# Graph attention on 128 samples: the first eight normalised inputs and the last six probability tiles are transposed on TensorE

### What does this kernel compute?

```python
h = jnp.maximum(_layernorm(x, axis=-1), 0.0)          # x: (128, 128, 384) float32
q = _heads(h @ Wq + bq); k = _heads(h @ Wk + bk); v = _heads(h @ Wv + bv)   # 6 heads of 64
scores = jnp.einsum('bhqd,bhkd->bhqk', q, k) / np.sqrt(64)
bias = jnp.where(adj, 0.0, -9e15)[:, None]            # adj: (128, 128, 128) bool
probs = jax.nn.softmax(scores + bias, axis=-1)
ctx = jnp.einsum('bhqk,bhkd->bhqd', probs, v)         # then heads side by side: (128, 128, 384)
return x + ctx @ Wf + bf
```

### Which lines change?

Transposes on TensorE replace the block transposes and the DMA round trips of the first eight samples' `h` (`BY_PE_FIRST`) and of the last six samples' probabilities (`BY_PE = 122`, so samples 122 to 127); their results go to PSUM (`ps_ctx` for `h`, `ps_qk` for probabilities, which is free of projections by then). ScalarE and VectorE read the high and low parts of `h` straight from PSUM, and each copies half of a turned probability tile. Each engine has its own order for the prologue and for the last steps. The weights are loaded and split in another order, the zeros of the second group of keys are written by GpSimd instead of VectorE and ScalarE, masks are made in the prologue, and in the first steps the scores stand ahead of the next query and key tiles. The loop itself does the same work in the same places.

```diff
-    SPLIT_HI_AT = (START + 4, START + 4, START + 5, START + 6)
-    SPLIT_LO_AT = (START + 5, START + 5, START + 6, START + 7)
-    ZERO_AT = START + 7
+    BY_PE_FIRST = 2 * GROUP
+    EARLY = -GROUP - 1
     END = B + LAG_C
+    TAIL = B - GROUP - 1
+    BY_PE = TAIL - 1
...
-        def zero_k(eng, group, e):
-            to = k_zeros(group, e)
-            ones_and_zeros = ident[k_rows(e), None, :].broadcast_to([D, to.shape[1], P])
-            if e == 0:
-                eng.tensor_scalar(to, ones_and_zeros, 0.0, None, ALU.mult).then_inc(k_zeroed, 1)
-            else:
-                eng.activation(to, ones_and_zeros, ACT.Copy, scale=0.0).then_inc(k_zeroed, 1)
...
+        def by_pe(it, s):
+            return isinstance(it, int) and BY_PE <= s < B
+        def p_half(s, half):
+        def p_half(s, half):
+            return pT[:, s % 2, :, half * HALF:(half + 1) * HALF, :].rearrange("p i h n -> p h i n")
+        def p_bank(half):
+            return ps_qk[half][:, 0:HALF * P].rearrange("p (h i n) -> p h i n", h=HALF, i=Q)
...
             def turn_h_out(it, s):
-                if not inside(it, s):
-                    return
-                read, made = [held(sp, v) for v in (pairs(it, s, 16), count(it, s, plus=1))]
+                if not inside(it, s) or s < BY_PE_FIRST:
+                    return
...
             def turn_h_in(it, s):
-                if not inside(it, s):
-                    return
-                split, out_there = [held(sp, v) for v in (pairs(it, s), pairs(it, s, 16 * Q, 16 * Q))]
...
             def turn_out(it, s):
-                if not inside(it, s):
+                if not inside(it, s) or by_pe(it, s):
...
             def turn_in(it, s):
-                if not inside(it, s):
+                if not inside(it, s) or by_pe(it, s):
...
                 if isinstance(it, int) and s == START + 1:
                     load_w(W_Q)
-                    load_w(W_K)
...
                 if isinstance(it, int) and s == START + 3:
-                    load_w(W_V)
+                    load_w(W_K)
                 if isinstance(it, int) and s == START + 5:
...
+                    load_w(W_V)
+                if isinstance(it, int) and s == START + 7:
                     load_w(W_F)
...
+            def zero_k_late(e):
+                to = k_zeros(1, e)
+                pool.tensor_scalar(to, some_values(e, to.shape[1]), 0.0, None, ALU.mult).then_inc(k_zeroed[1], 1)
+                pool.wait_ge(k_zeroed[1], e + 1)
+            def pass_on(s):
+                pool.wait_ge(hT_first, s + 2)
+                pool.sem_inc(hT_split)
...
-                if not inside(it, s):
-                    return
-                wait(pool, hT_hi_ready, pairs(it, s, plus=1))
+                if not inside(it, s) or s < BY_PE_FIRST:
...
-                if isinstance(it, int) and s + LEAD_M < GROUP:
+                if s < 0:
                     norm_factors(it, s + LEAD_M)
+                    make_mask(it, s + 2)
+                    if s == EARLY:
+                        pool.wait_ge(norm_ready, BY_PE_FIRST)
+                        zero_k_late(0)
+                        zero_k_late(1)
+                        for first in range(0, BY_PE_FIRST, 2):
+                            pass_on(first)
+                    return
                 add_bf(it, s - LAG_F)
...
-                if not isinstance(it, int) or s + LEAD_M >= GROUP:
-                    norm_factors(it, s + LEAD_M)
+                norm_factors(it, s + LEAD_M)
...
                     return
-                wait(act, h_blocks_ready, count(it, s, plus=-1))
+                if s < BY_PE_FIRST + 2:
+                    wait(act, hT_ready, s - 1)
+                else:
+                    wait(act, h_blocks_ready, count(it, s, plus=-1 - BY_PE_FIRST))
...
+            def split_w(i):
+                act.wait_ge(w_loaded[i], 16)
+                act.activation(w_hi[:, i, :, :], w_raw[:, i, :, :], ACT.Copy).then_inc(w_hi_ready, 1)
+            def hT_first_to_hi(s):
+                act.wait_ge(hT_ready, s + 1)
+                act.activation(hT_hi[:, :, s, :], ps_ctx[s % 2][:, 0:H].rearrange("p (c n) -> p c n", c=C),
+                               ACT.Copy).then_inc(hT_first_hi, 1)
...
+                if not inside(it, s) or s < BY_PE_FIRST:
...
                 wait(act, v_ready, count(it, s, plus=2 - RING))
-                wait(act, hT_loaded, pairs(it, s, 16, 16))
+                wait(act, hT_loaded, late_pairs(it, s, 16, 16))
...
+            def copy_turned(it, s):
+                if not by_pe(it, s):
+                    return
+                act.wait_ge(p_turned, s - BY_PE + 1)
+                act.activation(p_half(s, 0), p_bank(0), ACT.Copy).then_inc(p_copied, 1)
...
+            def early(s):
+                if s < START + 3:
+                    layer_norm(0, s + LEAD_N)
+                elif s < EARLY:
+                    hT_first_to_hi(s + 9)
+                    layer_norm(0, s + LEAD_N)
+                    if s == START + 4:
+                        split_w(W_Q)
+                    if s == EARLY - 1:
+                        split_w(W_K)
+                else:
+                    for first in (GROUP, GROUP + 1):
+                        hT_first_to_hi(first)
+                        layer_norm(0, first + 2)
+                    drain_qk(0, s, slice(0, 2))
+                    for first in (GROUP + 2, GROUP + 3):
+                        hT_first_to_hi(first)
+                    split_w(W_V)
             def step(it, s):
-                exps(it, s)
+                if s <= EARLY:
+                    early(s)
...
+                if in_tail(it, s):
+                    if s % 2 and s < B:
+                        exps(it, s, range(HALF))
+                        ctx_to_hi(it, s - LAG_C)
+                        ctx_to_hi(it, s - LAG_C + 1)
+                        exps(it, s, range(HALF, NH))
+                        copy_turned(it, s - 1)
+                    elif s < B:
+                        exps(it, s, range(NH))
+                        copy_turned(it, s - 1)
+                    if s == B:
+                        ctx_to_hi(it, B - 2)
+                        copy_turned(it, B - 1)
+                        ctx_to_hi(it, B - 1)
+                    return
+                exps(it, s, range(NH))
                 if s % 2:
                     ctx_to_hi(it, s - LAG_C)
                     ctx_to_hi(it, s - LAG_C + 1)
                 drain_qk(it, s, slice(0, 1 - s % 2))
-                layer_norm(it, s + LEAD_N)
...
-                wait(pe, pT_loaded[s % 2], lap(it, s, 2) * 16)
+                if by_pe(it, s):
+                    pe.wait_ge(p_copied, 2 * (s - BY_PE + 1))
+                else:
+                    wait(pe, pT_loaded[s % 2], lap(it, s, 2) * 16)
...
+            def transpose_h(s):
+                wait(pe, hT_first, s - 1)
+                pe.wait_ge(h_ready, s + 1)
+                for c in range(C):
+                    last = pe.transpose(ps_ctx[s % 2][:, c * P:(c + 1) * P], h_rows[:, s % 2, c * P:(c + 1) * P], ident[:])
+                last.then_inc(hT_ready, 1)
+            def turn_probs(s):
+                pe.wait_ge(p_copied, 2 * (s - BY_PE))
+                pe.wait_ge(qk_drained, B // GROUP * TILES)
+                pe.wait_ge(probs_ready, s + 1)
+                for h in range(NH):
+                    last = pe.transpose(ps_qk[h // HALF][:, h % HALF * P:(h % HALF + 1) * P], probs[:, s % 2, h, :], ident[:])
+                last.then_inc(p_turned, 1)
+            def tail(s):
+                if s < B:
+                    if s % 2:
+                        context(0, s - LAG_C)
+                        context(0, s - LAG_C + 1)
+                    if s == TAIL:
+                        turn_probs(s - 1)
+                    project_v(0, s + LEAD_V)
+                    if s > TAIL:
+                        turn_probs(s - 1)
+                    scores(0, s + 1)
+                    project_out(0, s - LAG_C)
+                if s == B:
+                    context(0, B - 2)
+                    project_out(0, B - 3)
+                    turn_probs(B - 1)
+                    project_out(0, B - 2)
+                    context(0, B - 1)
+                    project_out(0, B - 1)
...
                 slots = slice(g % 2 * GROUP, g % 2 * GROUP + GROUP)
                 for t, number in group_tiles(it, s):
-                    if t == 0:
+                    if t == 0 and isinstance(it, int) and g < BY_PE_FIRST // GROUP:
...
             def step(it, s):
-                if isinstance(it, int) and s < 1:
-                    project_qk(it, s)
-                    project_v(it, s + LEAD_V)
+                if in_tail(it, s):
+                    tail(s)
+                    return
+                if s < EARLY:
+                    if s >= START + 3:
+                        transpose_h(s + 9)
+                elif s == EARLY:
+                    transpose_h(GROUP)
```

(171 more changed lines are left out.)

### Where does the old version spend its time?

How to read it: one execution, slowest core, us unless ns; L and a number is a source line. 1 busy time by engine, 2 the same in 40 slices (tenths; PEclk the granted TensorE clock), 3 DMA queues, 4 the chain that set the end, 5 groups by cost and what they waited for, 6 DMA issues and landing times.

```text
span 1121.0 us, 27666 instructions
## 1 busy us (share of the span) xinstructions
PE 1062.1 (95%) x6720; PEld 955.7 (85%) x6720; DVE 865.4 (77%) x2982; ACT 698.3 (62%) x2152; POOL 649.7 (58%) x1351
## 2 busy tenths in 40 slices
PE   0789999999999999999999999999999999999986
PEld 0568899899989989998998999999898999989975
DVE  5667878788787888878788787878878788887663
ACT  4555766666666666666666666666666666676541
POOL 3336566665656666575566656656566665655442
PEclk9899999999999999999999999999999999999998
DMA  7447777777877777787787787778778777867554
GB/s 220 108 116 212 214 214 224 212 230 212 223 215 211 225 211 227 217 220 215 207 222 219 218 230 206 225 207 225 215 219 233 196 231 211 223 206 212 142 160 136
DMA packets 200859, 231.74 MB, mean 207 GB/s; under 512 B 22912, under 2 KB 176256, under 8 KB 200832
## 3 DMA queue, kind: packets, MB, share of 16 engines
q1 hardware_dynamic: 200832, 231.43, 72.7%
HBM read 130.68 MB, written 100.66 MB: 206 GB/s over the span
## 4 chain that ended last, share of the span: by engine, by line
PE 86%; DMA 5%; DVE 3%; POOL 2%; SPq 1%; issue 1%; ACT 1%; DVEq 0%; POOLq 0%; ACTq 0%
PE ps_qk L538 33%; PE ps_v L538 18%; PE ps_out L538 16%; PE ps_sc L555 11%; PE ps_ctx L567 8%; DMA turned<-shared 2%; DMA shared<-turned 2%; POOL shared L439 1%; SPq L341 1%; DMA shared<-in_L_gnn_Wf_dram 1%; DVE shared L677 1%; DMA h_turned<-h_blocks 0%; ACT shared L477 0%; DVE shared L653 0%; POOL hT_lo L430 0%
## 5 line engine op out<-in xcount | busy, mean ns | idle before, releaser
L477 ACT ACTIVATE shared<-shared,neg_max 128x128 f32<-128x128 f32 x768 | 298.2, 390 | 290.0 <-DVE neg_max L653 290.0
L439 POOL TENSOR_SCALAR shared<-shared,inv_sum 128x128 f32<-128x128 f32 x768 | 269.5, 372 | 263.3 <-DVE inv_sum L670 263.3
L538 PE MATMUL ps_qk<-hT_hi,w_hi 128*128 128x512 f32 x576 | 231.2, 401 | 37.1 <-POOL hT_lo L430 35.4
L677 DVE STREAM_TRANSPOSE shared<-shared 128x768 f32<-128x768 f32 x128 | 125.3, 979 | 149.6 <-POOL shared L439 149.5
L538 PE MATMUL ps_qk<-hT_lo,w_hi 128*128 128x512 f32 x576 | 229.0, 398 | 0.0
L538 PE MATMUL ps_qk<-hT_hi,w_lo 128*128 128x512 f32 x576 | 228.0, 396 | 0.0
L653 DVE CUSTOM_DVE_ANT_0 shared<-ps_sc,mask 128x128 f32<-128x128 f32 x768 | 171.6, 286 | 3.5 <-issue 1.4
L496 ACT ACTIVATE k_parts<-ps_qk,bias_qk 64x512 fp32r<-64x512 f32 x192 | 131.2, 683 | 68.1 <-PE ps_qk L538 65.7
L538 PEld LDWEIGHTS ps_qk<-hT_hi,w_hi 128*128 128x128 f32 x576 | 109.2, 190 | 58.8 <-issue 31.1
L555 PE MATMUL ps_sc<-k_parts,q_parts 128*128 128x256 f32 x1152 | 157.3, 281 | 0.7 <-DVE neg_max L653 0.7
L694 DVE SCALAR_TENSOR_TENSOR k_parts<-ps_qk,bias_qk,k_parts 64x512 fp32r<-64x512 f32 x192 | 141.6, 737 | 16.3 <-ACT k_parts L496 14.6
(11 more groups left out here) (39 smaller groups left out, 1713.6 us busy)
## 6 DMA issues: line engine op xcount, KB each, us to landing
turned<-shared SPq DMA_DIRECT2D x512, 96.0 KB, 2.7
shared<-turned SPq DMA_DIRECT2D x128, 384.0 KB, 3.5
x_in<-in_x_dram SPq DMA_DIRECT2D x128, 192.0 KB, 3.5
h_turned<-h_blocks SPq DMA_DIRECT2D x256, 96.0 KB, 2.0
hT_in<-h_turned SPq DMA_DIRECT2D x64, 384.0 KB, 5.1
x_res<-in_x_dram SPq DMA_DIRECT2D x128, 192.0 KB, 3.7
out_dram<-out_rows SPq DMA_DIRECT2D x128, 192.0 KB, 3.5
adj_in<-in_adj_dram SPq DMA_DIRECT2D x32, 64.0 KB, 3.1
```

Of the source, the lines that this page charges most:

```text
L439: last = pool.tensor_scalar(probs[:, s % 2, h, :], probs[:, s % 2, h, :], inv_sum[:, h:h + 1], 1.0, ALU.mult, ALU.mult)
L477: last = act.activation(probs[:, s % 2, h, :], probs[:, s % 2, h, :], ACT.Exp, bias=neg_max[:, h:h + 1], scale=-1.0, accum_out=row_sum[:, ...
L538: last = pe.matmul(o, lhsT, rhs, start=(n == 0), stop=(n == 3 * C - 1))
L677: dve.transpose(blocks.rearrange("p (j h n) -> p h j n", j=Q, h=NH), probs[:, s % 2, :, :].rearrange("p h (j n) -> p h j n", j=Q)).then_in ...
```

### How long did it take before?

| what | value |
|---|---|
| time, median of 3 | 1124.05 us (1123.31 to 1124.96) |
| profiled execution: its time | 1122.84 us |
| profiled execution: its span | 1121.0 us |
| TensorE matmuls busy | 1062.1 us (95%) |
| VectorE busy | 865.4 us (77%) |
| ScalarE busy | 698.3 us (62%) |
| GpSimd busy | 649.7 us (58%) |
| mean DMA rate | 207 GB/s |
| TensorE busy, 0 to 30 us | 0.00 us |
| TensorE busy, 30 to 40, 40 to 50, 50 to 60 us | 8.70, 6.88, 8.26 us, at a granted clock of 1.00, 0.98, 0.68 |
| TensorE busy, 1050 to 1070 us | 20.00 us |
| TensorE busy, 1070 to 1121 us | 35.96 us of 51.0 us; granted clock 0.54 from 1100 to 1110 us |
| TensorE in steady steps (1046 to 1070 us) | one sample's values 1.59, scores 1.06, output projection 1.56; contexts of two samples 1.46; one query or key tile 2.10 us |
| one sample's six exponentials on ScalarE, in the last steps | 2.43 us |
| one sample's normalisation on GpSimd | 2.12 us |

### What did the forecast say?

The prediction took TensorE as nearly always busy between the ends, so idle time at start and end decides: 1124 - 22 (start) - 10 (tail) = 1092 us, range 1083 to 1104 us, with chance 0.95 of faster.

### Faster or slower?

The kernel now needs 2.4% less time.

The changed kernel takes 1096.74 us (median; 1094.66 to 1097.98), beside 1123.68 us for the kernel before on the same chip: a ratio of 0.9757 with a 95% interval of 0.9737 to 0.9776, some 27 us less. The profiled execution took 1095.78 us, its span is 1093.9 us.

What follows compares the result with a forecast made beforehand.

Steps and rivals of the forecast that it cites:

- only the two ends count: Whole kernel: TensorE has almost no idle time from about 60 to 1070 us, unchanged, so start and end decide everything.
- The first tile near 15 us: Start: TensorE's first tile begins near 15 us, 16 us earlier, if ScalarE copies rows and splits weights in between.
- four samples split by about 13 us: Start: without the round trips, four samples are normalised, transposed and split by about 13 us; query weight there by 10 us.
- 22 us for the whole start: Start: total saving counted for the prologue and first groups, 22 us off the 1124 us.
- the hold-up by GpSimd's zeros: Start: GpSimd's zeros of the second key group may delay the first scores by a few microseconds.
- The second group's first tile: Start: the second group needs no wait and begins about 20 to 25 us earlier than its 51.74 us.
- 10 us for the tail: Last steps: total saving counted, 10 us, with the end near 1111 us instead of 1121 us.
- 5 to 9 us of transposes on TensorE: Last steps: transposes add 5 to 9 us to TensorE's own remaining work.
- about 1 us of transposes and 0.6 us of copy: Last steps: cost per sample turned on TensorE, so the last sample alone gives 7 us.
- TensorE's pause at 1073.7 us: Last steps: where the first of two DRAM round trips in the chain starts, 8 to 9 us each.
- the prediction's count of TensorE's remaining work: Last steps from 1070.5 us: 29 us of projections, scores, contexts, outputs, plus transposes, 2 to 3 us waits, 3 us sum and store.
- The way to the other side: Both ends: fixed ScalarE and GpSimd order starves first groups, transposes eat the tail's gain: about 1127 us; slower given 0.02.

### Why was the prediction right, and where 6 us of it went missing?

**Main cause.** The kernel became 27 us faster (1123.68 to 1096.74 us) because round trips through DRAM at both ends, where TensorE had too little other work to cover them, were replaced by TensorE transposes: TensorE's 35.4 us of waits for the low parts of the rows at the start are gone, and so are the two passes of 8 to 9 us each in the chain of waits of the last steps, where TensorE's idle time fell from 15.1 to 4.7 us. With the new start and the old last steps the kernel took 1107.45 us (ratio 0.9867), so the start gives about 15 us and the last steps 10 to 11 us. For the last steps a run shows that the transposes themselves are the cause (below). For the start it is in part argued: no run separates the transposes of the rows from the rest of the start's new order, and only one piece of that order was tried alone. From 90 us to the last steps TensorE is busy almost without a gap in both kernels.

**That only the two ends count** was right, but the start reaches further than the 60 us that the prediction gave it: from 60 to 90 us TensorE was idle for 7.0 us before and for 2.6 us after. TensorE's busy time is 1062.1 us before and 1064.7 us after, and the added transposes show as 60 more instructions.

**The first tile near 15 us**: measured 15.00 us, instead of 31.15 us, and 15.65 us in a second trace. The prediction had four samples split by about 13 us and left ScalarE's queue some room behind that; the fourth sample's low part was done at 14.40 us. Splitting the fourth weight later in the old kernel, with nothing else, took 1121.68 us (ratio 0.9989, interval to 1.0002), and TensorE then began at 30.08 us: so this part of the weights' order carries about 1 of the 16 us. The transposes are what is left beside the rest of the order, which was not tried.

**22 us for the whole start, the step that was mis-sized**: measured 15.7 us, by a mark in the unchanged steady steps (1054.14 to 1038.49 us), 14.0 us by the same mark in a second trace, and 14.9 us by the run with the new start alone. The term that was mis-sized is the hold-up by GpSimd's zeros, which the prediction named and put at "a few microseconds", before the first scores. It cost a wait of 11.5 us and about 3 us of work at half clock behind it (a tile in 4.22 us instead of 2.10, and 2.27 us instead of 1.59 for the first values), and it struck earlier, at the sixth tile.

Two things were missed. One is the size: the same zeros for one half of the rows take 1.75 us on VectorE, 2.76 us on ScalarE and 7.97 or 8.54 us on GpSimd, 16.5 us in a row. The other is the path: it is not the zeros that were waited for, but the ninth sample's norm factors queued behind them on GpSimd, then its normalisation in ScalarE's fixed order, and behind that the drain of a key tile which had long been ready. Runs show this as cause and not only as neighbourhood: with half of the zeros moved to ScalarE the wait fell from 11.5 to 3.0 us, as much as GpSimd's work was shortened (8.5 us), and the time to 1090.03 us; with all of them moved the wait was gone and the time was 1091.73 us. By the medians 5 to 7 us come back, by the ratios 3 to 7 us, and about 6 us were missing.

Not all 14 us came back, because in both kernels a shorter pause is left, and TensorE's half clock behind it: 3.0 us at the same tile with half of the zeros moved, 3.9 us before the first scores with all of them moved. With the zeros off GpSimd, in part or wholly, the mark stands 22.6 and 22.8 us ahead of the kernel before, and by the medians the start is worth 20 to 22 us: the 22 us counted were about right for a start without this hold-up.

The second group's first tile was forecast 20 to 25 us earlier than its 51.74 us. It began at 47.17 us, behind the first values and scores, which the new order puts ahead of it; the first scores began 11.5 us earlier, and 20.9 us earlier with all the zeros moved.

What the trace shows here of GpSimd agrees in direction with the Trainium skill (GPSIMD Engine Reference, section 3.1), where an elementwise operation with two inputs takes 4497 ns there and 2293 ns on VectorE, a ratio of 1.96; an estimate from that page would have been 3.4 us for 1.75 us on VectorE. The measured ratio for this one-input operation is 4.6, and the measurement decides.

**10 us for the tail**: measured 11.5 us by the traces and 10 to 11 us by the runs. The prediction counted 5 to 9 us of transposes on TensorE, and they are about 4: six of them take 0.65 to 0.81 us per sample. A sample was put at about 1 us of transposes and 0.6 us of copy; in the chain they take 0.65 to 0.81 and 0.44 us. The stretch that the prediction called TensorE's pause at 1073.7 us was not a pause of 11 us: TensorE waited 1.27 us at first and was busy for 8.15 of the 11.02 us until the turned probabilities were there. The passes in the chain must therefore not be added up as idle time (two of 8 to 9 us, against 10.4 us of idle time saved); the prediction's count of TensorE's remaining work avoided this. That TensorE would become the limit there was right: it is busy without a gap from 1050 to 1079 us. With the new order of the last steps but the probabilities still turned through DRAM the kernel took 1106.27 us, about 1 us less than with the old last steps: the transposes themselves are worth 9 to 10 us.

**The way to the other side**, that fixed orders on ScalarE and GpSimd starve the first groups, was the right place to look: it did happen, but the wait and the half clock behind it took about 14 us together, and taking their cause away gave back 5 to 7 us: a part of the start's gain, not all of it. The predicted 1092 us is 4.7 us below the measured 1096.74 us; the range from 1083 to 1104 us holds it. That the sum came so close is in small part luck: the start was 6 to 8 us short of its 22 us, and the tail up to 1.5 us better than its 10 us.

### What carries over to other kernels?

At the ends of a pipeline, where too little else is there to hide it, a transpose on TensorE with a copy out of PSUM (about 1.3 us a sample here) beats a round trip through DRAM (8 to 9 us with its block transpose and issues), even where the round trip is free in the steady state. Work moved to an idle engine must be priced by a row of that engine, and then every engine's queue behind it must be followed until it reaches the one that limits: here 16.5 us of zeros nobody needed yet cost a wait of 11.5 us through two other engines. Long fill work is better split between engines or put where nothing urgent stands behind it: moving half of it was as good as moving all. And a transfer in the chain of waits is not idle time of the busiest engine: read that engine's own waits beside it.

### What did the runs show of the hardware that was not expected?

- GpSimd wrote 64 x 3072 zeros in 7.97 us while VectorE does the same operation in 1.75 us and ScalarE in 2.75 us. (A second one took 8.54 us.)
- A small GpSimd operation (the power for the norm factors, 128 x 1) takes 0.55 us by itself and took 1.52 us both times that it began while VectorE split a weight (1.35 us). The Trainium skill (SBUF — State Buffer, section "Who interferes with whom") says that a VectorE instruction with two inputs in SBUF contends with a GpSimd instruction that reads SBUF; the trace agrees, with these numbers.
- Behind a pause of 3.0 us TensorE ran most of the next tile at half clock, in the kernel with half of the zeros moved (3.68 us instead of 2.10 us; granted clock 0.60 from 31.7 to 35.4 us). Behind one of 1.93 us before a sample's contexts (changed kernel, at 71.61 us) came values at 0.52 us per matmul instead of 0.34 us, at a granted clock of 0.53 from 72.5 to 75.3 us. In the last steps of the kernel before, six pauses of 0.48 to 1.27 us between 1073 and 1100 us left it at 1.00.
